# Flamingo block with expert feed-forward: the order of GpSimd's scatters and lo probabilities in the last attention steps, and of the routing behind the last out projections

**Profiler page.** One profiled execution on the slowest core, in us unless ns is written; L12 is line 12 of the kernel. 1 busy time (PEld: TensorE's weight loads), 2 busy tenths in 40 slices (PEclk: granted clock), 3 DMA queues, 4 the chain that ended last, 5 costly groups with the idle time before them and its releaser, 6 DMA issues. The chain is left out here.

```text
span 1000.4 us, 22929 instructions
## 1 busy us (share of the span) xinstructions
PE 881.5 (88%) x8250; PEld 536.4 (54%) x8250; DVE 695.5 (70%) x1661; ACT 568.0 (57%) x1022; POOL 528.5 (53%) x643
## 2 busy tenths in 40 slices
PE   4877999999999899999989999998782899899990
PEld 2334555555555555555555555554441788677770
DVE  5568897677877877787787778768668655454540
ACT  4367676556756655766565576555630466455550
POOL 6212244353457546546745644556756254766765
PEclk9999999999999999999999999999995899999995
DMA  7537942844544364354436333664255598999997
GB/s 266 145 96 231 314 123 74 241 118 115 155 121 113 87 192 111 79 148 132 105 91 190 110 78 75 200 208 117 90 175 203 139 193 190 186 218 205 218 175 100
DMA packets 120511, 153.22 MB, mean 153 GB/s; under 512 B 42961, under 2 KB 75729, under 8 KB 119633
## 3 DMA queue, kind: packets, MB, share of 16 engines
q1 hardware_dynamic: 96624, 101.77, 35.8%
q0 software_dynamic: 16864, 37.40, 18.9%
q10 hardware_dynamic: 6912, 12.59, 4.0%
HBM read 67.06 MB, written 56.56 MB: 124 GB/s over the span
## 5 line engine op out<-in xcount | busy, mean ns | idle before, releaser
L708 POOL TENSOR_TENSOR Pl<-P,Ph 128x512 f16<-128x512 f32 x128 | 152.5, 1203 | 167.0 <-ACT Ph L796 166.7
L793 ACT ACTIVATE P<-ST 128x512 f32<-128x512 f32 x256 | 154.4, 603 | 112.7 <-PE ST L1516 109.1
L994 DVE TENSOR_REDUCE mx<-MX 128x1 f32<-128x512 f32 x256 | 168.6, 684 | 26.1 <-PE MX L1501 25.8
L796 ACT ACTIVATE Ph<-ST 128x512 f16<-128x512 f32 x256 | 155.8, 609 | 0.4
L758 POOL DMA_INDIRECT out_dram<-V,Ph x78 | 121.9, 1562 | 64.0 <-ACT V L948 42.3
L1718 PE MATMUL MX<-heads,tiles 128*128 128x256 f16 x936 | 116.8, 276 | 7.6 <-DVE heads L1397 7.6
L1528 PE MATMUL PV<-V,Ph 128*128 128x65 f16 x1024 | 111.0, 194 | 7.9 <-issue 7.5
L1528 PEld LDWEIGHTS PV<-V,Ph 128*128 128x128 f16 x1024 | 96.1, 97 | 28.3 <-issue 9.6
L1530 PE MATMUL PV<-V,Ph 128*128 128x64 f16 x1024 | 111.2, 195 | 0.0
L1532 PE MATMUL PV<-V,Pl 128*128 128x65 f16 x1024 | 110.8, 193 | 0.0
L1718 PEld LDWEIGHTS MX<-heads,tiles 128*128 x936 | 90.3, 99 | 27.9 <-issue 10.9
(11 more groups left out here) (268 smaller groups left out, 1888.7 us busy)
## 6 DMA issues: line engine op xcount, KB each, us to landing
heads<-expert_rows SPq DMA_DIRECT2D x39, 516.0 KB, 4.9
heads<-q_hi SPq DMA_DIRECT2D x124, 64.0 KB, 2.6
heads<-k_hi SPq DMA_DIRECT2D x124, 64.0 KB, 2.7
second_norm<-in_x_dram SPq DMA_DIRECT2D x28, 256.0 KB, 3.1
out_dram<-second_norm SPq DMA_DIRECT2D x28, 256.0 KB, 2.6
tiles<-in_x_dram ACTq DMA_DIRECT2D x24, 256.0 KB, 3.1
tiles<-in_ctx_dram ACTq DMA_DIRECT2D x24, 256.0 KB, 3.8
expert_rows<-zero_rows SPq DMA_DIRECT2D x8, 516.0 KB, 5.4
```

Of the source, the lines that this page charges most:

```text
L708: nc.gpsimd.tensor_tensor(Pl[:, hh, c, :], P32[:, c, :], Ph[:, hh, c, :], ALU.subtract).then_inc(pl_pool, 1)
L793: nc.scalar.activation(P32[:, c, :], ST[:, c % 2, :], ACT.Exp, scale=0.125 / SC2).then_inc(p_ready, 1)
L796: nc.scalar.activation(Ph[:, hh, c, :], ST[:, c % 2, :], ACT.Exp, scale=0.125 / SC2).then_inc(ph_ready, 1)
L994: nc.vector.tensor_reduce(out=mx[:, k // TT, k % TT:k % TT + 1], in_=MX[:, (k + odd) % 2, :], axis=AXX, op=ALU.max).then_inc(mx_taken, 1)
```

**Old kernel.**

- time, median of 3 runs: 998.78 us (998.74 to 1004.36)
- profiled execution: 1002.09 us, span 1000.4 us
- PE busy: 881.5 us (88%)
- DVE busy: 695.5 us (70%)
- ACT busy: 568.0 us (57%)
- POOL busy: 528.5 us (53%)
- GpSimd's lo probabilities (line 708): 128 of 1203 ns, 152.5 us
- GpSimd's row scatters (line 665): 60 records of 1004 ns, 60.2 us

**Computes.**

```python
x = x + tanh(g_xattn) * attention(layernorm(x), ctx, Wq, Wk, Wv, Wo, bo)
x = x + tanh(g_ffn) * experts(layernorm(x), gate_w, Wu, Wv, Wo)
# attention: 8 batches of 512 tokens, 8 heads of 64, softmax over 512 context rows, out @ Wo + bo
# experts: logits = h @ gate_w (8 experts); top_k 2; w = softmax(topv)
#   s_e = silu(h @ Wu[e]) * (h @ Wv[e]), Wu[e], Wv[e]: 512 x 128; Y_e = s_e @ Wo[e], Wo[e]: 128 x 512
#   out = w_1 * Y_first + w_2 * Y_second
```

**Patch.** In steps 30 and 31 the eight scatters of batch 5 are issued one to three at a time at other places of GpSimd's order, and in step 31 the lo probabilities of the first head come ahead of the factors and the bias; the places of batch 5 are worked out at the end of step 29 instead of in step 30. Behind the steps the four last out projections stand in a row on TensorE, with logits, turned rows and ranks behind them, and the x2 rows of VectorE follow suit. The loads of the residual tiles from step 5 on are issued by ScalarE, for the tile of the next step, and no longer by SP. The order in which the general PSUM banks are used follows.

```diff
--- before.py
+++ after.py
@@ -84,9 +84,8 @@
             names.append(("ranks", b - 2))
         names += second
     n = steps - 4
-    names += [("logits", n - 2), ("x2T", n - 1), ("logits", n - 1), ("ranks", B - 2)]
-    for k in (n, n + 2):
-        names += [("x2T", k), ("x2T", k + 1), ("logits", k), ("logits", k + 1)]
+    names += [("logits", n - 2), ("x2T", n - 1), ("logits", n - 1), ("x2T", n), ("x2T", n + 1), ("ranks", B - 2)]
+    names += [("logits", n), ("logits", n + 1), ("x2T", n + 2), ("x2T", n + 3), ("logits", n + 2), ("logits", n + 3)]
     names.append(("ranks", B - 1))
     return names
 
@@ -449,10 +448,7 @@
                                  mrow[TT * h:TT * h + TT, :]).then_inc(m_dma[s], 16)
 
             def load_residual(n):
-                k = n % 2
-                since(sp, x2_st[k], n // 2 * 16)
-                since(sp, xn2_ready, 2 * (n - 1))
-                sp.dma_start(X2[:, k, :], xt[n // TT, n % TT]).then_inc(x2_ld[k], 16)
+                sp.dma_start(X2[:, n, :], xt[0, n]).then_inc(x2_ld[n], 16)
 
             def load_last_residuals():
 
@@ -544,7 +540,8 @@
                     if g == 4:
                         for k in range(2):
                             sp.wait_ge(fw_st[k], len(PIECES) // 3 * 16)
-                    load_residual(g - 4)
+                    if g < 6:
+                        load_residual(g - 4)
                 if g < STEPS - 2:
                     arrange(g)
                 if g < STEPS - 1:
@@ -655,16 +652,14 @@
                 pool.wait_ge(xn2_ready, 2 * n + 2)
                 nc.gpsimd.tensor_tensor(row_part(n, 1), xn2_of(n), row_part(n, 0), ALU.subtract).then_inc(row_split, 1)
 
-            def scatter(w, h):
+            def scatter(w, *which):
 
                 pool.wait_ge(pos_ready, w + 1)
                 hold()
-                for t in (2 * h, 2 * h + 1):
-                    for k in range(K):
-                        c = t * K + k
-                        nc.gpsimd.indirect_dma_start(table, bass.IndirectOffsetOnAxis(pos_st[:, w % 2, c:c + 1], 0),
-                                                     row_of(TT * w + t, True), None) \
-                            .then_inc(scattered[w % 2][h], 16)
+                for c in which:
+                    nc.gpsimd.indirect_dma_start(table, bass.IndirectOffsetOnAxis(pos_st[:, w % 2, c:c + 1], 0),
+                                                 row_of(TT * w + c // K, True), None) \
+                        .then_inc(scattered[w % 2][c // (2 * K)], 16)
 
             def name_outsiders(e):
 
@@ -697,10 +692,13 @@
                 if g == 0:
                     pool.wait_ge(qk_dma[1], QK_DMAS * 16)
                     nc.gpsimd.memset(zero_row, 0.0).then_inc(zero_ready, 1)
-                if g >= 5:
+                last = g == STEPS - 1
+                if g >= 5 and not last:
                     factors2(g - 5)
-                if b:
+                if b and not last:
                     add_bias(g - 4)
+                if g == STEPS - 2:
+                    scatter(b - 2, 0, 1)
                 for hh in range(2):
                     hd = b * HB + 2 * j + hh
                     for c in (2, 3):
@@ -708,18 +706,27 @@
                         nc.gpsimd.tensor_tensor(Pl[:, hh, c, :], P32[:, c, :], Ph[:, hh, c, :],
                                                 ALU.subtract).then_inc(pl_pool, 1)
                     if hh == 0:
+                        if last:
+                            factors2(g - 5)
+                            add_bias(g - 4)
+                        if g == STEPS - 2:
+                            scatter(b - 2, 2)
                         if 5 <= g < STEPS - 1:
                             row_lo(g - 5)
-                        if b >= 2 and j == 3:
-                            scatter(b - 2, 1)
+                        if g == STEPS - 2:
+                            scatter(b - 2, 3)
+                        if 2 <= b < B - 1 and j == 3:
+                            scatter(b - 2, 4, 5, 6, 7)
                         if 12 <= g < 28 and j < 2:
                             name_outsiders((g - 12) // 4 * 2 + j)
-                if b >= 2 and j == 2:
-                    scatter(b - 2, 0)
+                if 2 <= b < B - 1 and j == 2:
+                    scatter(b - 2, 0, 1, 2, 3)
                 if g == STEPS - 3:
                     add_last_biases()
-                if g == STEPS - 1:
-                    row_lo(g - 5)
+                if g == STEPS - 2:
+                    scatter(b - 2, 4, 5, 6)
+                if last:
+                    scatter(b - 2, 7)
                 if j == 3 and b < B - 2:
                     factors(b + 2)
 
@@ -727,16 +734,17 @@
                 for j in range(4):
                     step(b, j)
             factors2(LAST - 1)
+            row_lo(LAST - 2)
             row_lo(LAST - 1)
             factors2(LAST)
+            factors2(LAST + 1)
             row_lo(LAST)
-            for n in (LAST + 1, LAST + 2):
-                factors2(n)
+            factors2(LAST + 2)
             row_lo(LAST + 1)
             factors2(LAST + 3)
             for w in (B - 2, B - 1):
-                scatter(w, 0)
-                scatter(w, 1)
+                scatter(w, *range(4))
+                scatter(w, *range(4, 8))
 
             for r in range(2):
                 pool.wait_ge(x2_st[r], TILES // 2 * 16)
@@ -833,6 +841,13 @@
 
                 nc.scalar.dma_start(x_in[:, t, :], xt[b, t]).then_inc(x_ld[t], 16)
                 nc.scalar.dma_start(c_in[:, t, :], ct[b, t]).then_inc(c_ld[t], 16)
+
+            def load_residual(n):
+
+                k = n % 2
+                act.wait_ge(x2_st[k], n // 2 * 16)
+                act.wait_ge(xn2_ready, 2 * (n - 1))
+                nc.scalar.dma_start(X2[:, k, :], xt[n // TT, n % TT]).then_inc(x2_ld[k], 16)
 
             def gap_exp(w):
                 act.wait_ge(gap_ready, w + 1)
@@ -907,6 +922,8 @@
                 if b == 0:
                     piece_hi(3 * j + 1)
                 exps(hd + 1, 1, 1)
+                if 5 <= g < STEPS - 1:
+                    load_residual(g - 3)
                 if b:
                     hi_part(("oT", g - 4), oT[0][:], 1.0)
                 if more:
@@ -923,16 +940,13 @@
             for b in range(B):
                 for j in range(4):
                     step(b, j)
-            normalise2(LAST - 2)
             for t in range(TT):
                 act.wait_ge(end_filled, t + 1)
                 nc.scalar.activation(end_oT[:, t, 0], end_turned[t].rearrange("p (c n) -> p c n", c=KC),
                                      ACT.Copy).then_inc(end_hi, 1)
-            normalise2(LAST - 1)
-            normalise2(LAST)
+            for n in range(LAST - 2, TILES):
+                normalise2(n)
             gap_exp(B - 2)
-            for n in range(LAST + 1, TILES):
-                normalise2(n)
             gap_exp(B - 1)
 
             def unit_hi(s):
@@ -1336,7 +1350,7 @@
                     lo_part(("oT", g - 4), oT[1][:], oT[0][:], 1.0)
                 if j == 1 and b >= 2:
                     best_two(b - 2)
-                if j == 2 and b >= 2:
+                if j == 2 and 2 <= b < B - 1:
                     places(b - 2)
                 if g == 10:
                     outsiders()
@@ -1351,6 +1365,8 @@
                 head_out(hd, b % 2)
                 if j == 1 and b >= 2:
                     take_ranks(b - 2)
+                if g == STEPS - 3:
+                    places(b - 2)
                 if b == 0:
                     piece_lo(3 * j + 2)
                 if more:
@@ -1362,23 +1378,21 @@
             head_out(B * HB - 1, (B - 1) % 2)
             for t in range(TT):
                 last_lo(t)
-            x2_rows(LAST)
+            for n in range(LAST, TILES):
+                x2_rows(n)
             take_logits(LAST - 2)
             take_turned(LAST - 1)
-            x2_rows(LAST + 1)
             take_logits(LAST - 1)
             logit_gap(B - 2)
             best_two(B - 2)
-            x2_rows(LAST + 2)
-            x2_rows(LAST + 3)
-            take_ranks(B - 2)
-            places(B - 2)
             take_turned(LAST)
             take_turned(LAST + 1)
+            take_ranks(B - 2)
             last_row_lo(LAST + 2)
-            for n in (LAST, LAST + 1):
-                take_logits(n)
+            take_logits(LAST)
+            places(B - 2)
             last_row_lo(LAST + 3)
+            take_logits(LAST + 1)
             for n in (LAST + 2, LAST + 3):
                 take_turned(n)
             for n in (LAST + 2, LAST + 3):
@@ -1685,19 +1699,20 @@
             pe.wait_ge(o_ready, B * HB)
             for t in range(TT):
                 last_turn(t)
-            last_out(0)
+            for t in range(TT):
+                last_out(t)
             logits(LAST - 2)
             turn_rows(LAST - 1)
-            last_out(1)
             logits(LAST - 1)
-            last_out(2)
-            last_out(3)
```

(13 more changed lines are left out.)

**Estimate beforehand.** TensorE was taken as the bound up to about 700 us, GpSimd in the last two attention steps. 5.2 us gained less 1.1 lost gave 4.1, taken as 3.5: 995.3 us, range 991 to 999.5.

**Outcome.** Faster: a run takes 0.59% less time than it did.

| | before | after |
|---|---|---|
| median of 18 runs | 1002.86 us (998.74 to 1007.81) | 996.46 us (993.08 to 1002.44) |
| profiled execution, span | 1002.09, 1000.4 us | 996.74, 995.0 us |

The ratio of after to before is 0.9941, 95% interval [0.9923, 0.9959]: 0.0059 of 1002.86 us is 5.9 us less time, 4.1 to 7.7 by the interval.

The account below looks back on a forecast made before the run.

Parts of the forecast that it names:

- GpSimd bounds the last two steps: Last two attention steps: claimed GpSimd is the bound there, TensorE up to about 700 us; no size of its own.
- The gain of step 31: Last attention step: last heads turned 5.2 us earlier, from 2.0 for the first pair, 1.7 for the second, 1.5 for the clock.
- The first term: Last step, GpSimd: with probabilities ahead of factors and bias the first lo pair starts about 717 us, bringing back 2.0 us.
- The clock term: Last step, TensorE: a shorter stretch at the low clock (0.66 from 720 to 730 us) was estimated to give 1.5 us.
- Nothing for step 30: Step 30, GpSimd: pauses take in some scatters, two now stand ahead of lo probabilities; net gain put at nothing.
- 1.1 us lost behind the steps: Behind the steps: out projections save about 1.7 us on TensorE, yet last logits come 1.1 us later, counted from turned heads.
- 0.6 us held back in the expert units by the sixteen scatters behind the places: Expert units: scatters end only 1.4 us earlier and may hold back the third unit, so 3.5 us was taken, not 4.1.
- Residual loads count as nothing: Residual loads: moving them to ScalarE's queue was counted as no gain and no loss.
- The way to a slower kernel: Step 30's two scatters cost about 2.5 us, the low clock stays, later places hold back the units: 1001 us.

**Why the prediction was right, and where steps of it were wrong.**

The measured time fell by 5.9 us (4.1 to 7.7), from 1002.86 to 996.46 us. Forecast were 3.5 us less and 995.3 us, range 991 to 999.5, no change beyond 1%. The time came out inside the range, and the direction and a change within 1% came out as said.

The closeness of the time is in part luck. The forecast started from 998.78 us, the median of three runs; over 18 runs the kernel before takes 1002.86. The start was 4.1 us too low and the gain 2.4 us too small, and the two offset each other: 3.5 us off 1002.86 would have been 999.4. The gain that was forecast, 0.35%, lies outside the measured interval of 0.41 to 0.77%. The traces show 4.3 us of the 5.9, close to the 4.1 that the steps of the forecast gave before a last deduction of 0.6 for the expert units; the other 1.6 us stay open.

**The main cause** is the place of batch 5's eight row scatters in GpSimd's order. Before, four stood at the end of step 30 and four between the two heads' lo probabilities of step 31, 5 us a block. With GpSimd's order in the two steps alone (and the places of batch 5 early) the ratio was 0.9942, the change's own 0.9941. With everything of the change kept and only the scatters put back into the two blocks it was 1.0046. From the last maxima to the turned heads (from VectorE's cast of the last row maxima to its first lo part of the turned last heads) the three kernels took 22.4, 22.4 and 30.1 us, the kernel before 29.6. The work is the same. Before, the second block stood in front of the second head's lo probabilities:

```profile
722.08 1.09 POOL L665 DMA_INDIRECT expert_rows<-second_norm,pos_staged  x1 [0.17 <-issue]
...
726.01 0.96 POOL L665 DMA_INDIRECT expert_rows<-second_norm,pos_staged  x1 [0.30 <-issue]
```

After, four of the eight stand around the lo probabilities of step 30, largely in time in which GpSimd had waited for ScalarE: the step's last pair ends 6.0 us behind the last maxima instead of 5.6 (705.79 + 2.35 against 706.70 + 2.29). Three more follow while ScalarE makes the first exponentials of step 31, and GpSimd still waits 0.49 us for ScalarE before the first pair. The last one stands behind both pairs.

A second part of the change may share in the gain. With the scatters spread but the factors and the bias again ahead of the first pair of step 31, the ratio was 0.9974 (0.9956 to 0.9991): the trace shows 0.8 us lost in step 31, the ratio about 3. The new order with the scatters in blocks gained nothing (1.0046).

**GpSimd bounds the last two steps: right for step 31, wrong for step 30.** In the kernel before TensorE's one long wait in step 31 is

```profile
721.86 0.21 PE L1528 MATMUL PV<-V,Ph 128*128 128x65 f16 x1 [5.09 <-issue]
```

a weighted sum that begins as GpSimd's first pair ends (719.05 + 2.71 = 721.76). In the kernel after no wait of TensorE in step 31 is over 0.7 us until the heads are turned. In step 30 of the kernel before GpSimd waits for ScalarE 0.8 to 1.4 us at a time, VectorE is busy 9.76 us of the ten from 690 to 700 us, and TensorE's longest wait, 1.86 us, is for VectorE's row maxima.

**The gain of step 31: mechanism right, two of its terms wrong.** It was put at 2.0 us for the first pair, 1.7 for the second and 1.5 for the clock, 5.2 together; the stretch from the last maxima to the turned heads is 7.2 us shorter. The three measured, from the cast of the last maxima (703.43 us before, 702.17 after): the first pair starts 5.2 us earlier, the second pair ends a further 2.1 us earlier, and the clock gave nothing.

The first term failed in the step that let the first pair start "when its exponential ends, about 717". That exponential is of the second head; the pair's own ended at 713.06 + 0.62 = 713.68:

```profile
713.06 0.62 ACT L796 ACTIVATE Ph<-ST 128x512 f16<-128x512 f32 x1
...
716.44 0.59 ACT L796 ACTIVATE Ph<-ST 128x512 f16<-128x512 f32 x1
```

So the pair stood back by 5.4 us, not by 2.0. The way to see it is to count ScalarE's exponentials from the step's start: four slices for the first head, then those of the second.

The clock term failed because GpSimd, and not TensorE, was last here as well. VectorE's first lo part of the turned heads, before and after:

```profile
733.05 1.29 DVE L1054 SCALAR_TENSOR_TENSOR P<-ST,P 128x512 f16<-128x512 f32 x2 [1.38 <-ACT P L929]
```

```profile
724.58 1.29 DVE L1068 SCALAR_TENSOR_TENSOR P<-ST,P 128x512 f16<-128x512 f32 x2 [1.38 <-ACT P L945]
```

GpSimd's last lo probability ends at 726.99 + 2.28 = 729.27 and at 718.08 + 2.72 = 720.80 us, 3.78 us ahead of this row in both kernels. The low clock in between, 0.66 on average from 720 to 730 us, was hidden behind GpSimd.

**Nothing for step 30: wrong.** It is 2.2 us longer. The prediction put the pauses of GpSimd against the two scatters that now stand ahead of lo probabilities and called the sum nothing. Those scatters are innocent, for with no scatter in that place (scatters back in blocks) the step took 21.4 us, no shorter than the 21.0 with them. What costs is on VectorE: the places of batch 5 at the end of step 29 stand ahead of the row maxima of step 30. Timeline of TensorE, the kernel before and then the kernel after:

```profile
696.36 0.39 PE L1501 MATMUL MX<-heads 128*128 128x512 f16 x1 [1.86 <-DVE mx L994]
```

```profile
694.72 1.21 PE L1515 MATMUL MX<-heads 128*128 128x512 f16 x2 [3.65 <-DVE mx L1008]
```

and TensorE's clock was 0.64 from 692 to 696 us and 0.51 from 696 to 700 with the longer wait, 1.00 and 0.59 with the shorter. All four kernels with the early places show 3.65 or 3.66 us there and take 20.6 to 21.4 us for the step; the four with the places in step 30 take 16.0 to 18.8. Since +2.2 and -7.2 make -5.0, these faults cancelled, and by that luck the forecast sum of 5.2 us for both steps stood.

**1.1 us lost behind the steps: right.** Four out projections in a row were to save 1.7 us on TensorE, and VectorE's routing behind them to cost more. The last logits come 23.56 us behind the turned heads instead of 22.50, and with the new tail alone it is 23.56 too, at a ratio of 1.0025. The four projections in a row do save 1.7 us on the last x2 row (735.90 - 724.58 = 11.3 us against 746.08 - 733.05 = 13.0), and VectorE's routing behind them takes it back and more. The places of batch 6 are 3.2 us later (forecast 3.8). By the traces the change would be better without this part; the kernel with the steps alone has the shorter sum (86.1 against 86.7 us), though the two timed ratios, 0.9942 and 0.9941, don't tell them apart.

**0.6 us held back in the expert units by the sixteen scatters behind the places: not borne out.** The first unit starts even 0.3 us nearer to the last logits. By ScalarE's first copies of their rows, the third unit starts 10.3 us behind the first, 9.7 before, which looks like the forecast 0.6. But it is 10.3 too with GpSimd's order in the steps alone, where the scatters end 4.7 us ahead of the first unit as they did before (4.6), and 9.4 with the new tail alone, where they end only 2.1 us ahead. So the scatters are not what moves it. The expert part of single profiles varies by 4 us among kernels that share its code, so a term of 0.6 us for the whole part can be neither found nor ruled out.

**Residual loads count as nothing: right.** Alone they gave 0.9994 [0.9972, 1.0017], although they took away 19.5 us of GpSimd's waits for the tiles. In steps 27 to 29 GpSimd had that time.

**The way to a slower kernel** was that the two scatters ahead of the lo probabilities of step 30 cost 2.5 us. It was nearly right in its price (2.2) and wrong in its cause; it needed the gain of step 31 to fail as well, which it did not.

After the 5.09 us wait of the kernel before, TensorE's clock was at its lower level, 1.2 GHz (granted 0.50 from 722 to 726 us), and 512-column matmuls start 0.43 us apart:

```profile
723.97 0.63 PE L1454 MATMUL G<-wo_hi,oT_hi 128*128 128x512 f16 x1
724.40 0.63 PE L1454 MATMUL G<-wo_lo,oT_hi 128*128 128x512 f16 x1
```

In the kernel after, without such a wait, they start 0.215 us apart. By the Trainium skill (TensorE: Matmul & The Clock Gate, What's actually happening) the array's clock is gated to half, 1.2 GHz, when it has been idle. The traces agree.

**What to carry to other kernels.**

An in-order engine that is half idle on average can still be the bound of a step: look at what its long items stand in front of. Eight items of 1.3 us cost little when they stand in pauses, and the same kernel took some 10 us more when they stood in blocks ahead of what the busiest engine waits for. Moving one block from between the two pairs to behind them is not enough: that alone gave a ratio of 1.0016 (0.9995 to 1.0037). And what makes their data must move too: here the places had to be worked out a step earlier, and on VectorE they landed in front of the maxima and cost 2.2 us, so the next thing to try, in no run here, is a spot for them in VectorE's own pauses. A forecast also needs a start as well measured as the gain: three runs put the kernel before 4.1 us too low, more than the gain that was forecast.

**What the runs showed of the hardware beyond this.**

A wait can cost TensorE more than its length, but only where TensorE is last behind it. Behind the 5.09 us wait of the kernel before, the work from that weighted sum to the turning of the heads took 9.87 us (721.86 to 731.73), the same work 7.77 us (715.49 to 723.26) in the kernel after. There GpSimd's last lo probability set the end, so the low clock itself cost nothing.

With only the second block of scatters moved behind both pairs, TensorE had the same wait of 5.09 us and GpSimd was done 2.4 us earlier. The same work took 9.06 us (715.25 to 724.31), at a clock of 0.50 from 715 to 719 us, and the turned heads came 5.7 us behind the last lo probability instead of 3.8. Of the 2.4 us only 0.5 were left. With everything of the change but both blocks back, TensorE waited 6.26 us, until 728.94, and its clock was 0.50 up to 736 us.

Where VectorE worked out the places in step 30 of the kernel before, beside GpSimd's lo probabilities (from 706.70 us), one addition of 32 columns took

```profile
706.77 1.16 DVE L1118 TENSOR_TENSOR rank<-rank_counts,base 128x32 f32<-128x32 f32 x1
```

and after, beside GpSimd's one-column operations,

```profile
692.74 0.18 DVE L1132 TENSOR_TENSOR rank<-rank_counts,base 128x32 f32<-128x32 f32 x1
```

1.16 us is also about the length of one lo probability on GpSimd: the pair beside it took 2.29 us from 706.70. By the Trainium skill (SBUF — State Buffer, Who interferes with whom) an instruction of VectorE with two SBUF inputs contends with a GpSimd instruction that reads SBUF, and the later of the two is blocked until the other ends. The two rows agree with it. So working out the places early is cheaper by itself, about 1.8 us of VectorE instead of 3.6, and costs more only because of what waits for VectorE there.
